# Rank stage of a graph kernel written out trip by trip, with layer 0's projections placed in its trips

**Profile.** The page is one execution under the profiler, slowest core; times in us unless marked ns, Lnnn a source line. Parts: engine busy times, 40 slices in busy tenths (PEclk is TensorE's granted clock), DMA queues, the critical chain, the costliest instruction groups (busy, mean ns, idle before and its releaser), DMA issues.

```text
span 5515.4 us, 112099 instructions
## 1 busy us (share of the span) xinstructions
PE 3656.3 (66%) x28157; PEld 2826.0 (51%) x28157; DVE 2863.5 (52%) x10477; ACT 1524.4 (28%) x3922; POOL 2690.3 (49%) x2862
## 2 busy tenths in 40 slices
PE   2222266666666866666656777787778778777778
PEld 1111124444444344444435666676666666666667
DVE  5444444445444644444464555554555554555556
ACT  1000002555555155555532222211222221222220
POOL 5556512555555155555545555534555543555550
PEclk6555577898988978998878888898888888888889
DMA  2111125666667156666643222212222321322220
GB/s 45 20 21 22 21 93 175 172 173 170 173 170 167 64 164 174 174 173 169 170 108 103 83 84 83 83 53 79 83 82 84 85 65 59 85 83 80 83 85 30
DMA packets 375434, 563.79 MB, mean 102 GB/s; under 512 B 133582, under 2 KB 261631, under 8 KB 375361
## 3 DMA queue, kind: packets, MB, share of 16 engines
q0 software_dynamic: 155264, 442.19, 29.6%
q1 hardware_dynamic: 165304, 113.92, 7.2%
q10 hardware_dynamic: 54794, 6.81, 0.8%
HBM read 521.54 MB, written 41.08 MB: 102 GB/s over the span
## 4 chain that ended last, share of the span: by engine, by line
PE 32%; issue 18%; DVE 17%; another core or an unknown queue 16%; DVEq 6%; SPq 5%; DMA 4%; ACT 2%; ACTq 0%; POOL 0%; POOLq 0%
PE bank L1074 9%; PE bank L1087 7%; PE bank L963 5%; SPq L782 3%; PE bank L1030 2%; DVE ht L1643 2%; PE bank L1040 2%; DVE region L1723 2%; DVE ht L1630 2%; DMA rings<-edge_attr_T 1%; PE bank L1013 1%; DVEq L650 1%; DVE region L1653 1%; DVE rings L1710 1%
## 5 line engine op out<-in xcount | busy, mean ns | idle before, releaser
L555 POOL DMA_INDIRECT gring<-h_rows,gidx x1248 | 1185.1, 950 | 1031.7 <-DVE rings L1704 682.5
L1074 PE MATMUL bank<-nnwt,rings 128*128 128x256 f32 x3084 | 980.4, 446 | 297.8 <-DMA rings<-edge_attr_T 223.8
L1087 PEld LDWEIGHTS bank<-rings 128*128 128x128 f32 x6168 | 931.4, 221 | 416.1 <-DVE region L1723 264.0
L1087 PE MATMUL bank<-rings 128*128 128x96 f32 x6168 | 952.8, 306 | 272.9 <-DVE region L1723 195.4
L1704 DVE TENSOR_TENSOR rings<-bank,gring 128x256 f32<-128x256 f32 x1542 | 582.1, 419 | 944.1 <-remote 442.2
L1154 ACT ACTIVATE rings<-rings 128x512 f32<-128x512 f32 x771 | 485.6, 630 | 1810.4 <-DVE rings L1704 1348.3
L1074 PEld LDWEIGHTS bank<-nnwt,rings 128*128 128x128 f32 x3084 | 616.4, 222 | 390.7 <-DMA rings<-edge_attr_T 210.3
L1030 PE MATMUL bank<-rings 128*64 128x128 f32 x4096 | 396.4, 322 | 529.2 <-ACT rings L1187 198.5
L523 POOL DMA_INDIRECT gring<-kv_rows,gidx x512 | 489.9, 957 | 467.6 <-PE bank L1056 184.1
L523 POOL DMA_INDIRECT ht<-kv_rows,gidx x512 | 494.7, 966 | 415.4 <-PE bank L1056 238.4
L1723 DVE TENSOR_TENSOR region<-region,bank 128x192 f32 x1542 | 539.1, 350 | 133.2 <-issue 18.8
(11 more groups left out here) (247 smaller groups left out, 4269.7 us busy)
## 6 DMA issues: line engine op xcount, KB each, us to landing
rings<-node_in_window_T SPq DMA_DIRECT2D x256, 128.0 KB
rings<-edge_attr_T SPq DMA_DIRECT2D x1548, 16.0 KB
gring<-h_rows,gidx POOLq DMA_INDIRECT x1248
kv_rows<-rows SPq DMA_DIRECT2D x50, 258.0 KB, 2.6
gring<-kv_rows,gidx POOLq DMA_INDIRECT x512
ht<-kv_rows,gidx POOLq DMA_INDIRECT x512
region<-edge_records SPq DMA_DIRECT2D x13, 576.0 KB, 6.8
edge_records<-rings POOLq DMA_INDIRECT x416
```

What stands on the lines that cost most here:

```text
L555: g.indirect_dma_start(out=gring_r[:, 2 * u + k, :], out_offset=None, in_=h_d[l], in_offset=bass.IndirectOffsetOnAxis(ap=gidx_r[:, half, 2 ...
L1074: ins = pe.matmul(bank[slot % RL][:, k * D:(k + 1) * D], eat[:, b, 2 * (slot % 2) + k, :], nnwt[:, :], start=True, stop=True)
L1087: ins = pe.matmul(b[:, (2 * k + c) * SEG:(2 * k + c + 1) * SEG], prod[:, slot % RL, (2 * k + c) * P:(2 * k + c + 1) * P], one, start=True, ...
```

**Starting point.**

| | us |
|---|---|
| median of 3 runs (lowest to highest) | 5550.44 (5524.05 to 5554.39) |
| the profiled execution | 5517.37 |
| its span | 5515.4 |
| TensorE busy in the span | 3656.3 (66%) |
| VectorE busy | 2863.5 (52%) |
| GpSimd busy | 2690.3 (49%) |
| TensorE's granted clock, 300 to 520 us | 0.57 of full speed |
| TensorE's granted clock, 800 to 820 us | 1.00 of full speed |

**Computes.**

```python
def transformer_conv(x, edge_index, wq, bq, wk, bk, wv, bv, ws, bs, heads, out_ch):
    q = (x @ wq + bq).reshape(n, heads, out_ch)
    k = (x @ wk + bk).reshape(n, heads, out_ch)
    v = (x @ wv + bv).reshape(n, heads, out_ch)
    src, dst = (edge_index[0], edge_index[1])
    qi, kj, vj = (q[dst], k[src], v[src])
    alpha = jnp.sum(qi * kj, axis=-1) / math.sqrt(out_ch)
    ...   # softmax over the edges of each dst
    out = jax.ops.segment_sum(vj * alpha[..., None], dst, num_segments=n)
    return out.reshape(n, heads * out_ch) + x @ ws + bs
...
h = leaky_relu(batch_norm(transformer_conv(x, ...), g1, be1))
h = leaky_relu(batch_norm(transformer_conv(h, ...), g2, be2))
x = _layernorm(x + h)
...   # three relational layers: per-edge message relu(x[src] * (edge_attr @ nn_w.T + nn_b)),
...   # mean over each of 3 edge types at dst, @ W[r], plus x @ root + bias
return _layernorm(x + h)
```

**Patch.** TensorE and VectorE write the 26 trips out. A trip computes its four groups' ranks, then transposes feature block `trip` (bank 5), computes keys and values of block `trip - 1` (bank 6), and from trip 4 on one query or skip product (bank 7). VectorE makes the one-hots of the next trip between the row numbers of this one. ScalarE and GpSimd keep their loops. Six of the 28 products stay behind the tables. The loads of feature blocks move ahead; the job table's store moves behind the key and value stores, and the tables move from `ht` to other buffers, since `ht` is now written early. Layer 1 does the same work as before.

```diff
@@ -120,6 +122,35 @@
 def tile_of(trip, u, lag):
 
     return trip * U + (u - lag), (u - lag) % U, trip if u >= lag else trip - 1
+
+
+def jobs_before(trip):
+
+    return min(trip, NT) + min(max(trip - 1, 0), NT) + min(max(trip - NB4, 0), QSLOOP)
+
+
+def turned_job(i):
+
+    return jobs_before(i) + 1
+
+
+def kv_job(i):
+
+    trip = i + 1
+    return jobs_before(trip) + (1 if trip < NT else 0) + 1
+
+
+def qs_job(j):
+
+    if j >= QSLOOP:
+        return jobs_before(GTRIPS) + j - QSLOOP + 1
+    trip = j + NB4
+    return jobs_before(trip) + (1 if trip < NT else 0) + (1 if trip <= NT else 0) + 1
+
+
+def qs_of(j):
+
+    return (0, 3)[j % 4 // 2], j % 2, j // 4
 
 
 def quads_before(trip, u):
@@ -709,16 +742,17 @@
                                  eat_out[:, b % EO, :].rearrange("p (q e) -> p q e", q=4)).then_inc(s_eato[b % EO], 16)
...
             sp.wait_ge(event("rows_cleared"), 1)
-            sp.wait_ge(event("tab"), 1)
-            sp.dma_start(tab_d, tab).then_inc(s_tab, 16)
-            for i in range(NT):
-                load_rows(i, s_proj, i - 1 if 2 <= i < NT - 1 else None)
+            for i in range(2):
+                load_rows(i, None, None)
             for l in range(2):
-                kv_base = NT if l == 0 else NPROJ[0]
                 for i in range(NT):
-                    sp.wait_ge(s_pev, kv_base + i + 1)
+                    if l == 0 and i + 2 < NT:
+                        load_rows(i + 2, s_proj, turned_job(i) if i + 2 < NT - 1 else None)
+                    sp.wait_ge(s_pev, NPROJ[0] + i + 1 if l else kv_job(i))
                     sp.dma_start(kv_d[l][i * P:(i + 1) * P, :], kvrow[:, i % 2, :]).then_inc(s_kvo[i % 2], 16)
                 if l == 0:
+                    sp.wait_ge(event("tab"), 1)
+                    sp.dma_start(tab_d, tab).then_inc(s_tab, 16)
 
                     for slot in range(GU):
@@ -846,14 +880,17 @@
                                     start=c == 0, stop=c == CG - 1)
                 ins.then_inc(s_rank, 1)
 
-            for slot in range(GU):
-                ranks(0, slot)
-            with pe.Fori(1, GTRIPS - 1) as trip:
+            for trip in range(GTRIPS):
                 for slot in range(GU):
                     ranks(trip, slot)
-            for slot in range(GU):
-                ranks(GTRIPS - 1, slot)
+                if trip < NT:
+                    turn_block(pe, trip)
+                if 1 <= trip <= NT:
+                    keys_of_block(pe, 0, trip - 1, bank[6])
+                if NB4 <= trip < NB4 + QSLOOP:
+                    queries_of(pe, 0, *qs_of(trip - NB4), bank[7])
             pe.wait_ge(s_row, ROWSTEPS * G)
+            pe.wait_ge(s_pev, jobs_before(GTRIPS))
 
 
...
@@ -977,42 +1013,62 @@
                 ins = pe.transpose(bank[4 + n % 2][:, c * P:(c + 1) * P], rows[:, c * P:(c + 1) * P], ident[:, :])
             ins.then_inc(s_htp, 1)
 
+        def turn_block(pe, i):
+
+            slot = 2 if i == NT - 1 else i % 2
+            pe.wait_ge(s_xr[slot], 16 * (1 if slot == 2 else i // 2 + 1))
+            if i:
+                pe.wait_ge(s_pev, turned_job(i - 1))
+            for c in range(2):
+                ins = pe.transpose(bank[5][:, c * P:(c + 1) * P], xr[:, slot, c * P:(c + 1) * P], ident[:, :])
+            ins.then_inc(s_proj, 1)
+
+        def keys_of_block(pe, l, i, b):
+
+            if l == 0:
+                pe.wait_ge(s_small, 16 * 25)
+                pe.wait_ge(s_pev, turned_job(i))
+                if i:
+                    pe.wait_ge(s_pev, kv_job(i - 1))
+            for kc in range(2):
+                ins = pe.matmul(b[:, :].rearrange("p (k n) -> p k n", k=2), ht[:, kc, i * P:(i + 1) * P],
+                                wts[:, l, 1:3, kc, :], start=kc == 0, stop=kc == 1)
+            ins.then_inc(s_proj, 1)
+
+        def queries_of(pe, l, k, c, nb, b):
+
+            n = min(512, NP - nb * 512)
+            if l == 0:
+                pe.wait_ge(s_pev, turned_job(min(NT, (nb + 1) * NB4) - 1))
+                j = 4 * nb + 2 * (k // 3) + c
+                if 0 < j < QSLOOP:
+                    pe.wait_ge(s_pev, qs_job(j - 1))
+            for kc in range(2):
+                ins = pe.matmul(b[:, 0:n], wts[:, l, k, kc, c * P:(c + 1) * P],
+                                ht[:, kc, nb * 512:nb * 512 + n], start=kc == 0, stop=kc == 1)
+            ins.then_inc(s_proj, 1)
+
         def project(pe, l):
-            job = sum(NPROJ[:l])
+            if l == 0:
+                for j in range(QSLOOP, 4 * NB):
+                    if j >= QSLOOP + 4:
+                        pe.wait_ge(s_pev, qs_job(j - 4))
+                    queries_of(pe, 0, *qs_of(j), bank[j % 4])
+                return
+            job = NPROJ[0]
 
             def free(job):
-                if job >= 4:
-                    pe.wait_ge(s_pev, job - 3)
+                pe.wait_ge(s_pev, job - 3)
                 return bank[job % 4]
 
-            if l == 0:
-                for i in range(NT):
-                    slot = 2 if i == NT - 1 else i % 2
-                    pe.wait_ge(s_xr[slot], 16 * (1 if slot == 2 else i // 2 + 1))
-                    b = free(job)
-                    for c in range(2):
-                        ins = pe.transpose(b[:, c * P:(c + 1) * P], xr[:, slot, c * P:(c + 1) * P], ident[:, :])
-                    ins.then_inc(s_proj, 1)
-                    job += 1
-                pe.wait_ge(s_pev, NT)
             for i in range(NT):
-                if l:
-                    pe.wait_ge(event("leaky"), i * P // 512 + 1)
-                b = free(job)
-                for kc in range(2):
-                    ins = pe.matmul(b[:, :].rearrange("p (k n) -> p k n", k=2), ht[:, kc, i * P:(i + 1) * P],
-                                    wts[:, l, 1:3, kc, :], start=kc == 0, stop=kc == 1)
-                ins.then_inc(s_proj, 1)
+                pe.wait_ge(event("leaky"), i * P // 512 + 1)
+                keys_of_block(pe, l, i, free(job))
                 job += 1
             for k in (0, 3):
                 for c in range(2):
                     for nb in range(NB):
-                        n = min(512, NP - nb * 512)
-                        b = free(job)
-                        for kc in range(2):
-                            ins = pe.matmul(b[:, 0:n], wts[:, l, k, kc, c * P:(c + 1) * P],
-                                            ht[:, kc, nb * 512:nb * 512 + n], start=kc == 0, stop=kc == 1)
-                        ins.then_inc(s_proj, 1)
+                        queries_of(pe, l, k, c, nb, free(job))
                         job += 1
 
         def attention_tiles(pe, l):
@@ -1311,13 +1367,24 @@
 
             for slot in range(GU):
                 one_hot(0, slot)
-            for slot in range(GU):
-                rows_of(0, slot)
-            with v.Fori(1, GTRIPS) as trip:
-                for slot in range(GU):
-                    one_hot(trip, slot)
+            for trip in range(GTRIPS):
                 for slot in range(GU):
                     rows_of(trip, slot)
+                    if trip + 1 < GTRIPS:
+                        one_hot(trip + 1, slot)
+                if trip < NT:
+                    v.wait_ge(s_proj, turned_job(trip))
+                    v.tensor_copy(ht[:, :, trip * P:(trip + 1) * P], bank[5][:, 0:2 * P].rearrange("p (c n) -> p c n", c=2))\
+                        .then_inc(s_pev, 1)
+                if 1 <= trip <= NT:
+                    if trip == 1:
+                        v.wait_ge(s_small, 16 * 25)
+                        v.wait_ge(event("rows_cleared"), 1)
+                    keep_keys(v, 0, trip - 1, kv_job(trip - 1), bank[6])
+                if NB4 <= trip < NB4 + QSLOOP:
+                    if trip == NB4:
+                        v.wait_ge(event("cleared"), 1)
+                    keep_queries(v, 0, *qs_of(trip - NB4), qs_job(trip - NB4), bank[7])
 
             step(v.memset(cnt_t[:, NW:NWP], 0.0))
@@ -1567,52 +1632,53 @@
                 v.tensor_scalar(x1[:, i, :], x1[:, i, :], ln_mv[:, i, 0:1], ln_sd[:, i, 1:2], ALU.subtract, ALU.mult)\
                     .then_inc(s_ln, 1)
 
+        def keep_keys(v, l, i, job, b):
+
+            v.wait_ge(s_proj, job)
+            done = 16 * (l * ((NT + 1 - i % 2) // 2) + i // 2)
+            if done:
+                v.wait_ge(s_kvo[i % 2], done)
+            vec_n.inc(v.tensor_tensor(kvrow[:, i % 2, 0:D], b[:, 0:D], bias_kv[:, l, 0, :], ALU.add))
+            v.wait_ge(s_vec, vec_n.n)
+            v.tensor_tensor(kvrow[:, i % 2, D:].rearrange("p (h v) -> p h v", v=VW)[:, :, 0:HD],
+                            b[:, D:2 * D].rearrange("p (h v) -> p h v", v=HD),
+                            bias_kv[:, l, 1, :].rearrange("p (h v) -> p h v", v=HD), ALU.add).then_inc(s_pev, 1)
+
+        def keep_queries(v, l, k, c, nb, job, b):
+
+            n = min(512, NP - nb * 512)
+            v.wait_ge(s_proj, job)
+            if k == 0:
+                for g in range(2):
```

(54 more changed lines are left out.)

**Predicted.** It took GpSimd's scatters, starved of rows by VectorE's stops, and then layer 0's projection as the bounds. 5550 - 115 (projection off the path) - 30 (shorter stop) = 5405 us, range 5265 to 5480 us.

**Effect.** Faster: a run takes 3.2% less time than it did.

The changed kernel takes 5370.34 us (median of 4 runs, 5356.92 to 5377.65) against 5548.68 us before (4 runs, 5524.05 to 5554.39). The ratio is 0.968, 95% interval 0.965 to 0.972, which is 178 us.

A forecast was written before the change was run, and what follows sets the result against it.

The forecast's parts named there:

- the strongest way to the other side: Rank-stage trips: written-out code supplied more slowly while GpSimd scatters, 26 trips each over 5 us longer, near 5570 us; slower 0.08.
- the 30 us: Rank stage: gain counted from the unnamed stop shrinking in written-out trips with woven one-hots, most of the stop staying.
- The stop itself: VectorE standing still 10 to 12 us in almost every rank-stage trip, 244 us in all; most expected to stay.
- the good case: Rank stage: if the unnamed stop vanished, up to another 150 us would go, 5270 us in all.

The follow-up runs named there:

- second pair: The kernel before and the changed kernel, both with an and-mask (255 and 511) on two register values awaited in the relational layers: 5512.84 and 5379.91 us.

**Why the prediction was right in its total and wrong in one step.**

The forecast was 5405 us, in a range from 5265 to 5480; the kernel takes 5370.34 us instead of 5548.68 us.

**The main cause.** The projection of layer 0 left the path. Before, 130.2 us lay between the last scatter (717.4 us) and the first copy of the sorted records (847.6 us); after, 19.7 us (666.2 to 685.9). That is 110.5 us of the 178, and it was forecast as 115. With the trips written out but the projection put back behind them, the gap was 136.3 us again. In a second pair of both kernels, each with the same small addition in its relational layers, it shrank by 116.1 us, and that changed kernel was 109.8 us faster than the written-out one with the projection behind, on another chip. The six products left behind ran for 6.5 us, against 9 in the forecast. The profiled executions themselves are only 140 us apart, so the profiles do not place all of the 178 us; the second pair differs by 132.9 us.

**The moved work is nearly free.** The forecast had the trips keep their length with the work in them. The stage with it ended at 666.2 us, without it at 661.2 us. So the strongest way to the other side, written-out code that is supplied too slowly and makes each trip 5 us longer, did not come: a trip took 24.4 us instead of 26.4 (634.6 and 685.8 us over 26 trips). The room is that of VectorE's waits, which fell from 344 to 263 us in the stage while its busy time grew by 39. With GpSimd held back until all rows were ready, the row numbers were done at 372.4 us, and at 382.0 us with the moved work among them. In that held kernel the old projection, left whole, ran beside the scatters. It took 367 us instead of 125, and yet was off the path: the first copy came 6.0 us after the last scatter. Whether it could run whole beside a stage that is still making its row numbers, no run tested.

**The rank stage got shorter, but not for the reason that was given.** The forecast gave 30 us to it, on the ground that an unnamed stop of VectorE starts anew each time round the loop and may shrink when the trips are written out, with one-hots woven between rows. The step that failed is that ground: the restart of the loop is not what the trips paid for. Over all lines of VectorE the unnamed waits of the stage were 261 us with loops and 310 us written out in the old order, 257 and 275 us with the woven one: writing out did not shrink them. The stage's gain was 51.2 us in the recorded pair and 23.0 us in the second pair, so that the 30 us lie between the two is luck.

The part that repeats, 23 to 31 us, comes from the order: the next trip's one-hots woven between this trip's row numbers. With the loops kept and only that order changed, the last scatter moved from 694.0 to 663.3 us on one chip and the kernel from 5536.5 to 5507.2 us. With the trips written out in the old order it stayed at 685.7 us. In the loops' old order TensorE got all its groups at once and late, and VectorE waited 62 us for it; woven, 1 us. Against that, 50 us of short waits for VectorE's own results came up, so all its waits fell by 15 us, and where the rest of the 31 us lies the profiles do not say. Why the old order took until 717.4 us in the recorded profile and 687 to 694 us in two others stays open, and with it some 20 to 28 us of the 178; those two carried the small addition, which is not ruled out as the reason.

**The stop itself was rightly expected to stay.** VectorE stood still for some 10 us in almost every trip. Ahead of the first instruction of a row number 146 us of that are left where 244 were, but over all its lines the unnamed waits are 240 us instead of 268. The stop belongs to GpSimd's scattering: held back, GpSimd left no unnamed wait above 0.3 us on VectorE while the row numbers were made, with loops or without. It does not need fresh code: the kernel before was stopped 24 times between 60 and 640 us, while its instruction queues moved one packet from 60 to 680 us; the changed kernel with GpSimd held moved 21 packets between 40 and 380 us and was not stopped.
The Trainium skill, "Advanced Engine Details and Errata", section ISA Cache, gives lines of 16 KB or 256 instructions, two to a cache. Instruction queue q8's 42 packets for 0.69 MB in the changed kernel are that size, those of the other instruction queue, q14, are 8 KB (47 for 0.39 MB). That they are loads of such lines no run shows, and the stops come without them.
Nor is it one lock between two engines, since TensorE and ScalarE stand still too. In the changed kernel TensorE spends 76 us, 3.3 at most, ahead of products of one line that wait for nothing in the program, and ScalarE in the held kernel before 52 us, 1.9 at most, between two copies with no wait between them.
The Trainium skill, "SBUF — State Buffer", section Terms, has VectorE and GpSimd share a port pair that is held for one instruction, with TensorE and ScalarE on ports of their own; stops of 10 us of VectorE, across scatters of 1 us each, and those on the two other engines do not fit that rule. What in the scattering holds the engines' instruction streams is not shown by any run.

**The bound of the good case was too low.** It was put at 5270 us, from 416 scatters x 1.28 us = 532 us; by the forecast's own terms it is 5550 - 115 - 150 = 5285 us. With every row number ready they took 581 us (373.5 to 954.4), of which 42 us were waits for ScalarE's staging copies, and other pauses were up to 4.8 us. At that pace a stage that starts at 31.6 us ends near 613 us (an estimate: 31.6 + 581), so some 53 us were left after the change and not 100.

**What to carry to other kernels.**

Find the stage whose engines wait for one that is not theirs (here GpSimd's 416 scatters), and put later independent work into it in small pieces, one per trip: 110 us of projection went into it for 3 to 5 us. Feed the next trip's inputs between the steps of this one; that needed no written-out loop. Sum an unnamed wait over all lines of an engine before calling it smaller, as it can move to the next line. Price the pace of the bounding engine from a run in which nothing starves it, not from two neighbouring issues.

**What was not expected of the hardware.**

- While GpSimd issues indirect DMAs, VectorE stands still for up to 12.8 us with loops and 15.7 us in straight code, TensorE for up to 3.3 us between products that wait for nothing, and ScalarE for up to 1.9 us between two copies; a projection that takes 125 us alone took 367 us beside them.
- Masking two register values ahead of waits in the relational layers cost 59 us on one chip (5453.76 to 5512.84 us) and 65 us on another (5471.53 to 5536.46 us).
- The same kernel before took 5549, 5461, 5454 and 5472 us on four occasions; within each, the runs spanned at most 0.7%.
